# Turned projection of queries and keys in 512-token units, in a causal attention kernel on one core

## What was changed

Queries and keys are projected turned, with the head's dimension on the partitions and 512 tokens in a row, so that nothing is turned afterwards. A head has four such units (queries and keys of each half of the tokens), at steps 0, 2, 5 and 7 of the head before. The projection is made of float32r parts: 6 matmuls of 512 columns in a unit of queries and 3 in a unit of keys, between the scores and the turning of probabilities. The weights are split two heads ahead, the high part on ScalarE and the low part on GpSimd, out of one buffer; the inputs are split once in the opening. The rotary work is done on 512 columns, its third product at the start of the next step. The second copy of turned probabilities goes from VectorE to ScalarE. The scale of the scores moves from the rotary table into the operation that takes the maximum, and some buffers take the place of others that are no longer needed. The last three heads, not only the last, are written out behind the loop.

```diff
@@ attention0: buffers
-        w_q = [sb(f"w_q{b}", [P, KD, DH]) for b in range(2)]
-        w_k = [sb(f"w_k{b}", [P, DH]) for b in range(2)]
+        w_qk = sb("w_qk", [P, KD + 1, DH])
+        w_hi = [sb(f"w_hi{b}", [P, KD + 1, DH], F32R) for b in range(2)]
+        w_lo = [sb(f"w_lo{b}", [P, KD + 1, DH], F32R) for b in range(2)]
+        hT_hi, hT_lo = sb("hT_hi", [P, KD, T], F32R), sb("hT_lo", [P, KD, T], F32R)
+        ckvT_hi, ckvT_lo = sb("ckvT_hi", [P, T], F32R), sb("ckvT_lo", [P, T], F32R)
...
-        rope_a = [sb(f"rope_a{b}", [P, 2, DH]) for b in range(2)]
-        rope_b = [sb(f"rope_b{b}", [P, 2, DH]) for b in range(2)]
-        rope_r = [sb(f"rope_r{b}", [P, 2, DH]) for b in range(4)]
-        turned = [sb(f"turned{b}", [P, 2, P]) for b in range(2)]
-        probs = [sb(f"probs{b}", [P, T]) for b in range(4)]
-        probsT = [sb(f"probsT{b}", [P, NT, P]) for b in range(2)]
+        probs = [sb(f"probs{b}", [P, (5 + b) * P]) for b in range(4)]
+
+        rope_a = [hT[:, 0, b * 512:(b + 1) * 512] for b in range(2)]
+        rope_b = [hT[:, 1, b * 512:(b + 1) * 512] for b in range(2)]
+        rope_r = [ckvT[:, b * 512:(b + 1) * 512] for b in range(2)]
+        probsT = [wv_t[:, b * NT:(b + 1) * NT, :] for b in range(2)]
...
+        def unit(h, i, u):
+
+            if i < 0:
+                h, i, u = h - 1, i + NT, 1 - u
+            if i not in UNIT_STEPS:
+                return -1, 0, 0, 0
+            j = UNIT_STEPS.index(i)
+            return h + 1, 1 - u, j, 4 * (h + 1) + j
...
+        UNIT_STEPS = (0, 2, 5, 7)
+
+        def half(j):
+            return slice(j // 2 * 512, (j // 2 + 1) * 512)
@@ sync: weight loads
-                    wait_pos(sp, proj_done, NT * (h - 1))
-                    sp.dma_start(w_q[b][:], wq_d[:, :, bass.ds(h * DH, DH)]).then_inc(w_ready[b], 16)
-                    sp.dma_start(w_k[b][:], wk_d[:, bass.ds(h * DH, DH)]).then_inc(w_ready[b], 16)
+                    wait_pos(sp, w_split, h)
+                    sp.dma_start(w_qk[:, 0:KD, :], wq_d[:, :, bass.ds(h * DH, DH)]).then_inc(w_ready, 16)
+                    sp.dma_start(w_qk[:, KD, :], wk_d[:, bass.ds(h * DH, DH)]).then_inc(w_ready, 16)
@@ tensor: project(h, i, u, n) becomes project(h, u, j, n), turn_qk is gone
-                    for k in range(KD):
-                        pe.matmul(pj_ps[:, 0:DH], hT[:, k, i * P:(i + 1) * P], w_q[u][:, k, :],
-                                  start=(k == 0), stop=(k == KD - 1))
-                    pe.matmul(pj_ps[:, DH:2 * DH], ckvT[:, i * P:(i + 1) * P], w_k[u][:],
-                              start=False, stop=True, skip_group_check=True).then_inc(proj_done, 1)
-                    for j in range(2):
-                        mm = pe.transpose(o_ps[:, (2 + j) * P:(3 + j) * P], rope_r[b][:, j, :], ident[:])
-                    mm.then_inc(qk_turned, 1)
+                    if j == 0:
+                        pe.wait_ge(w_split, h + 1)
+                    parts = [(k, hT_hi[:, k, half(j)], hT_lo[:, k, half(j)]) for k in range(KD)]
+                    if j % 2:
+                        parts = [(KD, ckvT_hi[:, half(j)], ckvT_lo[:, half(j)])]
+                    for m, (k, x_h, x_l) in enumerate(parts):
+                        pe.matmul(pj_ps[:], w_hi[u][:, k, :], x_h, start=(m == 0), stop=False)
+                        pe.matmul(pj_ps[:], w_lo[u][:, k, :], x_h, start=False, stop=False)
+                        mm = pe.matmul(pj_ps[:], w_hi[u][:, k, :], x_l, start=False, stop=(m == len(parts) - 1))
+                    mm.then_inc(proj_done, 1)
@@ tensor: step (scores of tile i stand ahead of this, the turning of tile i-2 behind it)
-                        pe.wait_ge(qk_split, g + (2 if i == 0 else 1))
+                        if i % 4 == 0:
+                            pe.wait_ge(qk_split, 4 * h + 2 + i // 2)
...
+                    hn, un, j, n = unit(h, i, u)
+                    if coming(hn):
+                        project(hn, un, j, n)
...
-                    if real(hn):
-                        project(hn, tn, un, n)
@@ vector
-                    dve.tensor_tensor(rope_a[b][:].rearrange("p a (s d) -> p a s d", s=2), x.rearrange("p a (s d) -> p a s d", s=2),
-                                      cos.unsqueeze(2).to_broadcast([P, 2, 2, half]), ALU.mult)
-                    dve.scalar_tensor_tensor(rope_b[b][:, :, 0:half], x[:, :, half:DH], -1.0, sin, ALU.mult, ALU.mult)
-                    dve.tensor_tensor(rope_b[b][:, :, half:DH], x[:, :, 0:half], sin, ALU.mult).then_inc(ab_done, 1)
+                    dve.tensor_tensor(rope_a[j % 2], pj_ps[:], rope[:, 0, half(j)], ALU.mult)
+                    dve.tensor_tensor(rope_b[j % 2][0:P // 2], pj_ps[P // 2:P, :], rope[P // 2:P, 1, half(j)], ALU.mult)
+
+                def rope_second(j):
+                    dve.tensor_tensor(rope_b[j % 2][P // 2:P], pj_ps[0:P // 2, :], rope[0:P // 2, 1, half(j)], ALU.mult).then_inc(ab_done, 1)
...
+                    hn, un, j, n = unit(h, i - 1, u)
+                    if coming(hn):
+                        rope_second(j)
...
-                        dve.tensor_copy(probsT[tp % 2][:, 4:4 + w, :], t_ps[1][:, 0:w * P].rearrange("p (a c) -> p a c", a=w))\
-                           .then_inc(t_copied[1], 1)
+                    hn, un, j, n = unit(h, i, u)
+                    if coming(hn):
+                        rope_first(j, n)
@@ scalar
-                    act.activation(qk_hi[u][:, :, i * P:(i + 1) * P], x, ACT.Copy)
-                    act.activation(turned[i % 2][:], x, ACT.Copy).then_inc(qk_copied, 1)
+                def high_qk(u, j, n):
+                    act.wait_ge(rope_done, n + 1)
+                    act.activation(qk_hi[u][:, j % 2, half(j)], rope_r[j % 2], ACT.Copy).then_inc(qk_hi_done, 1)
+
+                def high_weights(h, u):
+
+                    act.wait_ge(w_ready, 32 * h + 32)
+                    wait_pos(act, proj_done, 4 * (h - 1))
+                    act.activation(w_hi[u][:], w_qk[:], ACT.Copy).then_inc(w_hi_done, 1)
...
+                    hn, un, j, n = unit(h, i - 2, u)
+                    if coming(hn):
+                        high_qk(un, j, n)
+                    if i == 2 and coming(h + 2):
+                        high_weights(h + 2, u)
...
+                        act.wait_ge(t_ready[1], hp * 4 + tp - 3)
+                        w = tp - 3
+                        act.activation(probsT[tp % 2][:, 4:4 + w, :], t_ps[1][:, 0:w * P].rearrange("p (a c) -> p a c", a=w),
+                                       ACT.Copy).then_inc(t_copied[1], 1)
...
+                act.activation(hT_hi[:, :, half(0)], hT[:, :, half(0)], ACT.Copy).then_inc(x_hi, 1)
+                high_weights(0, 0)
+                high_weights(1, 1)
+                act.activation(ckvT_hi[:, half(0)], ckvT[:, half(0)], ACT.Copy).then_inc(x_hi, 1)
...
@@ gpsimd (the normalisation of tile i-1 stands ahead in each step, as before)
-                    pool.tensor_tensor(rope_r[r][:], rope_a[b][:], rope_b[b][:], ALU.add).then_inc(rope_done, 1)
+                    pool.tensor_tensor(rope_r[j % 2], rope_a[j % 2], rope_b[j % 2], ALU.add).then_inc(rope_done, 1)
+
+                def split_weights(h, u):
+
+                    pool.wait_ge(w_hi_done, h + 1)
+                    pool.tensor_tensor(w_lo[u][:], w_qk[:], w_hi[u][:], ALU.subtract).then_inc(w_split, 1)
...
+                    pool.tensor_tensor(qk_lo[u][:, j % 2, half(j)], rope_r[j % 2], qk_hi[u][:, j % 2, half(j)], ALU.subtract).then_inc(qk_split, 1)
...
+                    hn, un, j, n = unit(h, i - 2, u)
+                    if coming(hn):
+                        split_qk(un, j, n)
+                    hn, un, j, n = unit(h, i - 1, u)
+                    if coming(hn):
+                        rope_sum(j, n)
+                    if i == 2 and coming(h + 2):
+                        split_weights(h + 2, u)
+
+                split_weights(0, 0)
+                pool.wait_ge(x_hi, 3)
+                pool.tensor_tensor(hT_lo[:, :, half(2)], hT[:, :, half(2)], hT_hi[:, :, half(2)], ALU.subtract).then_inc(x_lo1, 1)
+                split_weights(1, 1)
+                for j in range(4):
+                    rope_sum(j, j)
+                    split_qk(0, j, j)
                 steps(pool, step)
```

More of the change, by code:

```diff
@@ L113, in _ @@
                     dve.wait_ge(mod_ready, n + 1)
-                    dve.tensor_copy(modv[:, 0, n * 512:(n + 1) * 512], ps[n][:]).then_inc(mod_copied, 1)
+                    dve.tensor_copy(modv[0][:, n * 512:(n + 1) * 512], ps[n][:]).then_inc(mod_copied, 1)
                 dve.wait_ge(mod_copied, 3)
-                finish_modulation(dve, modv[:, 0].rearrange("p (a b d) -> p a b d", a=2, b=3), gneg, gsign, gate_step)
+                finish_modulation(dve, modv[0][:].rearrange("p (a b d) -> p a b d", a=2, b=3), gneg, gsign, gate_step)
 class NormSems:
@@ L329, in sem @@
             return sems[-1]
-        w_ready = [sem("w_ready0"), sem("w_ready1")]
```

(137 more changed lines are left out.)

15 lines of the change are left out of this document (removed).

## The program it belongs to

```python
q = (x @ wq).reshape(B, T, H, Dh)
c_kv = x @ w_down
kv_up = (c_kv @ w_up).reshape(B, T, H, 2 * Dh)
k, v = (kv_up[..., :Dh], kv_up[..., Dh:])
q = _apply_rope(q, 0)
k = _apply_rope(k, 0)
scores = jnp.einsum('bqhd,bkhd->bhqk', q, k) * scale
scores = jnp.where(causal[None, None, :, :], scores, jnp.float32(-jnp.inf))
attn = jax.nn.softmax(scores, axis=-1)
out = jnp.einsum('bhqk,bkhd->bqhd', attn, v).reshape(B, T, H * Dh)
return out @ wo
```

## Where the time went without the edit

| what | value |
|---|---|
| median of three runs | 943.6 us |
| the profiled execution's own time | 940.62 us |
| its span in the trace | 938.5 us |
| TensorE (PE) matmul busy | 829.6 us, 88% |
| VectorE (DVE) busy | 553.2 us, 59% |
| ScalarE (ACT) busy | 388.7 us, 41% |
| GpSimd (POOL) busy | 373.3 us, 40% |

### Its profile

How to read it: one execution, slowest core, us unless ns; L and a number is a source line. 1 busy time by engine, 2 the same in 40 slices (tenths; PEclk the granted TensorE clock), 3 DMA queues, 4 the chain that set the end, 5 groups by cost and what they waited for, 6 DMA issues and landing times. The chain is left out here.

```text
span 938.5 us, 18347 instructions
## 1 busy us (share of the span) xinstructions
PE 829.6 (88%) x5938; PEld 723.2 (77%) x5952; DVE 553.2 (59%) x1546; ACT 388.7 (41%) x906; POOL 373.3 (40%) x480
## 2 busy tenths in 40 slices
PE   3799999999999999999989864899188886999996
PEld 1589999999999999999879852567147774788885
DVE  4356666666666666666556547774852864454544
ACT  1265555555555665555552222232063213322221
POOL 0076666666665666666510002220210122444431
PEclk9799999999999999999999956899669895899998
DMA  8000000000000000000000091695200000112101
GB/s 313 18 9 10 10 9 8 0 8 8 8 8 8 8 8 0 8 8 0 1 1 1 7 318 40 219 287 173 87 1 33 29 1 1 61 52 56 41 25 45
DMA packets 23289, 45.33 MB, mean 48 GB/s; under 512 B 4305, under 2 KB 15953, under 8 KB 22609
## 3 DMA queue, kind: packets, MB, share of 16 engines
q1 hardware_dynamic: 22480, 42.71, 14.0%
q0 software_dynamic: 768, 2.10, 0.8%
HBM read 42.70 MB, written 2.10 MB: 48 GB/s over the span
## 5 line engine op out<-in xcount | busy, mean ns | idle before, releaser
L571 POOL TENSOR_TENSOR rope_r<-rope_a,rope_b 128x256 f32<-128x256 f32 x128 | 93.5, 730 | 187.6 <-DVE rope_b L486 154.8
L452 PE MATMUL o_ps<-probsT,ckv 128*128 128x128 f32 x1152 | 151.9, 277 | 3.5 <-ACT turned L534 2.4
L452 PEld LDWEIGHTS o_ps<-probsT,ckv 128*128 128x128 f32 x1152 | 138.5, 192 | 9.9 <-issue 7.9
L505 DVE CUSTOM_DVE_ANT_0 s_ps<-s_ps,mask_w 128x128 f32<-128x128 f32 (+7 forms) x128 | 98.0, 765 | 54.0 <-PE s_ps L430 52.0
L554 ACT ACTIVATE probs<-s_ps,nmax 128x128 f32<-128x128 f32 (+7 forms) x128 | 94.8, 741 | 34.1 <-DVE nmax L505 34.1
L588 POOL TENSOR_SCALAR probs<-probs,rinv 128x128 f32<-128x128 f32 (+7 forms) x128 | 95.9, 749 | 10.5 <-DVE rinv L498 10.5
L577 POOL TENSOR_TENSOR qk_lo<-turned,qk_hi 128x256 fp32r<-128x256 f32 x128 | 93.7, 732 | 4.7 <-ACT turned L534 4.7
L547 ACT ACTIVATE probsT<-t_ps 128x512 f32<-128x512 f32 (+3 forms) x128 | 66.2, 518 | 63.1 <-PE t_ps L440 61.5
L440 PE MATMUL t_ps<-ident,probs 128*128 128x128 f32 x576 | 83.7, 272 | 0.4 <-POOL probs L588 0.4
L399 PE MATMUL pj_ps<-w_q,hT 128*128 128x128 f32 x512 | 79.6, 278 | 3.7 <-DMA w_k<-in_w_k 3.4
L533 ACT ACTIVATE qk_hi<-o_ps 128x256 fp32r<-128x256 f32 x128 | 48.9, 382 | 81.2 <-PE o_ps L410 80.8
(11 more groups left out here) (266 smaller groups left out, 1893.4 us busy)
## 6 DMA issues: line engine op xcount, KB each, us to landing
e_up<-in_w_up SPq DMA_DIRECT2D x16, 768.0 KB, 5.1
e_dn<-in_w_dn SPq DMA_DIRECT2D x16, 384.0 KB, 6.2
wu<-in_w_up SPq DMA_DIRECT2D x14, 320.0 KB, 3.1
wo<-in_wo_p SPq DMA_DIRECT2D x1, 2048.0 KB, 10.4
w_q<-in_wq_split SPq DMA_DIRECT2D x16, 128.0 KB, 2.1
wd<-in_w_dn SPq DMA_DIRECT2D x14, 128.0 KB, 2.1
wmod<-in_L_wmod SPq DMA_DIRECT2D x1, 1536.0 KB, 6.4
wmod<-in_wmod_p SPq DMA_DIRECT2D x1, 1536.0 KB, 6.4
```

Of the source, the lines that this page charges most:

```text
L452: mm = pe.matmul(o_ps[:, 0:P], ckv[:, kb, :], probsT[tv % 2][:, kb, :], start=(kb == 0), stop=(kb == tv))
L505: dve.tensor_tensor_reduce(view, view, mask, -1.0, 3e38, ALU.add, ALU.min, nmax[:, i % 4:i % 4 + 1]).then_inc(max_done, 1)
L571: pool.tensor_tensor(rope_r[r][:], rope_a[b][:], rope_b[b][:], ALU.add).then_inc(rope_done, 1)
```

## On the chip

The kernel now needs 2.7% less time.

The changed kernel takes 918.8 us (median), against 943.6 us before: the ratio is 0.9733, with a 95% interval of 0.9706 to 0.9759. The profiled execution took 917.79 us, and its span is 916.0 us, 22.5 us under that of before.

What follows compares the result with a forecast made beforehand. TensorE was taken to set the pace of the attention steps. From 943.6 us, about 40 came off for its shorter projection and 6 were added for the opening, giving 910 us, between 896 and 930.

Steps and rivals of the forecast that it cites:

- What the shorter projection saves a head: TensorE in the attention steps: 7.0 us removed, 4.3 us added, net 2.7 us a head, about 40 us over heads 1 to 15.
- The other engines: VectorE, ScalarE and GpSimd in the attention steps: loads stay near their old sums, so nothing is added.
- strongest rival: Attention steps: fixed order closes a loop, stalling TensorE 3.5 us a head, 52 us in all, 962 us; slower had chance 0.07.
- The opening: Before the heads: first scores a little later than 54.91, first turned probabilities held for GpSimd; about 6 us lost.

## Afterwards

### Why the prediction was right

The forecast was 910 us, between 896 and 930; measured were 918.8 us, 24.8 us faster than before where 33.6 were forecast. TensorE was the limit and its work got shorter, as predicted. That the total came so near is partly luck, since three terms were off and partly cancel.

**The main cause.** TensorE was the limit of the attention steps (busy for 159.07 of 160 us), and the projection in float32r units takes less of its time. With the units spread over steps 1, 3, 5 and 7 in place of 0, 2, 5 and 7, a head falls from 27.0 to 23.3 us and the kernel takes 899.6 us: that is what the change holds for TensorE. As made, with units in the neighbouring steps 7 and 0, a head takes 24.8 us, since TensorE waits 1.4 to 1.8 us in each for VectorE's rotary products, 20.6 us over thirteen heads. In the sum of the profiled executions, the spread units would save 54.7 us between the first head and the last, where the prediction had 40; the placing gives 19.0 of them back; the opening takes 12.5, where the prediction had 6; and the stages behind the attention differ by 0.7. That leaves 22.5 us between the two spans, and 24.8 between the medians.

**What the shorter projection saves a head.** The prediction took one old projection with its turning as 0.87 us, eight times, against 18 new matmuls at 0.24 us, and got 2.7 us. The mechanism was right and the term too small. The eight intervals of a head are 0.87 to 1.02 us and sum to 7.35, of which 1.5 are the turning. The new units measure 4.1 us (twice 1.38 and twice 0.69). That is 3.2 us less, and the products with the latent, which stood ahead of the old projection, take 7.6 us a head from start to start with the units spread, where they took 8.2. With 0.2 us more of waiting, this makes the 3.7 us by which a head with spread units is shorter.

**The other engines.** The prediction said that their loads stay near their old sums, and added nothing for them. This step failed. VectorE's sum was no limit, but its order was: the rotary products of the unit of step 7 stand behind the maximum of the longest tile, their third product behind a copy, and the unit of step 0 comes on TensorE right behind the shortest scores. Moving only the units' steps took the wait away and 2.2% of the kernel's time of before, so it was the placing. The prediction's strongest rival came near it: the fixed order of the engines, with the longer rotary products in it, was to stall TensorE 3.5 us a head. But the rival meant a loop of exponential and next maximum; what came is a wait for the projection's one bank, of 1.4 to 1.8 us.

**The opening.** The prediction gave it 6 us, with the first scores a little later than before and the rest lost because the first normalisation would wait for GpSimd's sums and splits; it cost 12.5. This went another way. The first scores came 9.6 us later, and GpSimd, once through, was idle for 5.14 us ahead of its first normalisation. The scores are let go by a copy of ScalarE, which stands behind the rounding of the fourth unit, and that waits for GpSimd's sum. Half of the 9.6 us goes with the single buffer for weights, which the prediction had named without pricing it: ScalarE stood 3.8 us for the second head's weights ahead of rounding the inputs, and rounding the inputs first brought the first scores 4.9 us earlier. The rest is read from the timelines as the chain of four units through one bank, VectorE, GpSimd and ScalarE; no run altered that. The other 2.9 us are lost in the first head, where TensorE waits 2.7 us for the projection's bank. With the units spread these waits are gone, and the first head's mark comes 2.9 us earlier although the first scores come 0.8 later.

**The copy from VectorE to ScalarE.** The prediction gave it no term, and by itself it has none: moved alone in the kernel before, it left a head at 27.0 us, ratio 1.0019 (1.0005 to 1.0033). Inside the change it is needed. With it put back on VectorE the kernel took 936.9 us, ratio 0.9907. Of the 19.3 us that this adds between the first and the last head in the profiled execution, some 10 come from a lower granted clock of TensorE in six heads, behind a wait at step 0 of 1.8 to 2.1 us; the rest are longer waits, at step 0 and for normalised probabilities. With the units spread and the copy on VectorE the kernel took 909.6 us, at full clock in the heads, which is 10 us above the spread units alone: there TensorE waits for copies of outputs that VectorE makes later. So the copy's move saves TensorE time only where VectorE's results come late, and that is so with either placing of the units.

Left open: what projecting the unit of step 0 later in its step would bring, and what in the wait tips the clock, as waits of 1.8 to 2.1 us stand ahead of the six falls and waits of 1.6 to 2.1 us in heads without one.

### What to carry to other kernels

Where one engine is busy all the time, count what a change takes from it in its own starts, but then walk the other engines' fixed order through the shortest step: the sum of an engine's work can fit while a single result comes too late. Spread work that goes through one buffer evenly over the steps, and look first at the pair that stands closest. A part of a change that is worth nothing alone can carry most of the gain in company, so undo parts from the changed kernel as well as adding them to the old one.

### What the runs showed of the hardware

A subtraction of VectorE with both inputs in SBUF took 0.69 us alone and 2.42 us while GpSimd subtracted from SBUF too. Both are in the opening of the changed kernel, in the timelines of VectorE and GpSimd:

```profile
44.99 0.69 DVE L532 TENSOR_TENSOR ckvT_lo<-ckvT,ckvT_hi 128x512 fp32r<-128x512 f32 x1 [5.57 <-ACT ckvT_hi L584]
46.45 2.42 DVE L532 TENSOR_TENSOR ckvT_lo<-ckvT,ckvT_hi 128x512 fp32r<-128x512 f32 x1 [0.77 <-ACT ckvT_hi L586]
```

```profile
45.98 2.35 POOL L631 TENSOR_TENSOR hT_lo<-hT,hT_hi 128x1024 fp32r<-128x1024 f32 x1 [4.81 <-ACT hT_hi L585]
```

VectorE's second subtraction ends at 48.87, 0.54 us behind the end of GpSimd's at 48.33. The Trainium skill, in "SBUF — State Buffer", section "SBUF: two separate sides", says that these two engines share a pair of ports as an exclusive lock, held for the whole instruction by whichever starts first, and names VectorE operations with two SBUF inputs; the trace agrees. So does the kernel with the inputs rounded ahead of the second head's weights: there a VectorE subtraction that starts 0.47 us into a GpSimd subtraction of 1.00 us takes 1.07 us and ends 0.54 us behind it. In the heads VectorE's rotary products read one input from PSUM, and took 0.68 to 0.69 us at all times.

The clock of TensorE also fell behind a wait of some two microseconds in a head otherwise full of matmuls, which I had not thought of. With waits of 1.4 to 1.8 us at step 0 of each head it stayed at 1.00 over each of thirteen heads; with the copy back on VectorE and waits of up to 2.1 us it fell in six heads, to matmul starts of 0.43 us in place of 0.23. The granted clock was 0.50 over three microseconds behind one of these waits (273 to 276 us). The Trainium skill, in "TensorE: Matmul & The Clock Gate", Part 1, gives two levels, 1.2 and 2.4 GHz. The trace agrees: the granted clocks are 0.50 and 1.00, and the spacings stand 1.9 to 1.
